# Rows of maxima: who copies them out, and on which queue their transfers are issued

## The diff under test

The copy of the transposed maxima from PSUM to `max_rows` goes from VectorE to ScalarE. ScalarE then waits for its own copy and issues the three transfers itself; the sync queue no longer issues them. What is copied and moved, the steps and the semaphores stay.

```diff
@@ scalar: unit
-            if kind not in ("v", "qk", "sum", "turn1", "turn2", "count", "up", "turnx") or (kind == "up" and u[4]):
+            if kind not in ("v", "qk", "sum", "maxrow", "turn1", "turn2", "count", "up", "turnx") or (kind == "up" and u[4]):
                 return
...
+            elif kind == "maxrow":
+                wait(act, max_loaded, 48 * (PAIRS * b + (u[1] - 1) % PAIRS + 1))
+                nc.scalar.copy(max_rows[:], w[0:2 * NT, 0:P]).then_inc(drained[k], 1)
+                wait_drained(act, seg, it, u)
+                for i in range(2):
+                    nc.scalar.dma_start(q_b[u[1] % 2][i][64:65, 0:HW].bitcast(F32).rearrange("p (a n) -> p a n", a=IMG),
+                                        max_rows[i * IMG:(i + 1) * IMG, :].bitcast(F32)).then_inc(max_loaded, 16)
+                nc.scalar.dma_start(both_qb[u[1] % 2][64:65, :, HW:TP].bitcast(F32),
+                                    max_rows[2 * IMG:2 * NT, 0:TP - HW].bitcast(F32)).then_inc(max_loaded, 16)
@@ vector: unit
-            if kind in ("v", "sum", "turn2", "count", "turnx"):
+            if kind in ("v", "sum", "maxrow", "turn2", "count", "turnx"):
                 return
...
-            elif kind == "maxrow":
-                wait(dve, max_loaded, 48 * (PAIRS * b + (u[1] - 1) % PAIRS + 1))
-                nc.vector.tensor_copy(max_rows[:], w[0:2 * NT, 0:P]).then_inc(drained[k], 1)
@@ sync: step
-                if u[0] == "maxrow":
-                    wait_then(wait_drained, sp, seg, it, u)
-                    for i in range(2):
-                        sp.dma_start(q_b[u[1] % 2][i][64:65, 0:HW].bitcast(F32).rearrange("p (a n) -> p a n", a=IMG),
-                                     max_rows[i * IMG:(i + 1) * IMG, :].bitcast(F32)).then_inc(max_loaded, 16)
-                    sp.dma_start(both_qb[u[1] % 2][64:65, :, HW:TP].bitcast(F32),
-                                 max_rows[2 * IMG:2 * NT, 0:TP - HW].bitcast(F32)).then_inc(max_loaded, 16)
```

## What the kernel has to compute

```python
q = jnp.einsum('bsd,hdk->bhsk', x, wq)
k = jnp.einsum('bsd,hdk->bhsk', x, wk)
v = jnp.einsum('bsd,hdk->bhsk', x, wv)
scores = jnp.einsum('bhsk,bhtk->bhst', q, k) / jnp.sqrt(jnp.asarray(K, x.dtype))
probs = jax.nn.softmax(scores, axis=-1)
o = jnp.einsum('bhst,bhtk->bhsk', probs, v)
```

## Where the time went without the edit

| | before |
|---|---|
| time, median of 3 (range) | 4751.49 us (4749.53 to 4752.29) |
| profiled execution: time, span | 4757.83 us, 4756.0 us |
| TensorE matmuls busy | 4492.7 us, 94% |
| VectorE busy | 3214.1 us, 68% |
| ScalarE busy | 2300.4 us, 48% |
| GpSimd busy | 2948.3 us, 62% |
| mean granted TensorE clock | 0.979 of full speed |
| all transfers on the DMA queues | 159.01 MB, mean 33 GB/s |

### One profiled run, no edit

One profiled execution on the slowest core, in us unless ns is written; L12 is line 12 of the kernel. 1 busy time (PEld: TensorE's weight loads), 2 busy tenths in 40 slices (PEclk: granted clock), 3 DMA queues, 4 the chain that ended last, 5 costly groups with the idle time before them and its releaser, 6 DMA issues.

```text
span 4756.0 us, 93178 instructions
## 1 busy us (share of the span) xinstructions
PE 4492.7 (94%) x26597; PEld 3327.0 (70%) x26597; DVE 3214.1 (68%) x7726; ACT 2300.4 (48%) x5640; POOL 2948.3 (62%) x1803
## 2 busy tenths in 40 slices
PE   5999999999999999999999999999999999999996
PEld 3667767677676776767677676776767777677765
DVE  5557667676675776667676675776667676676744
ACT  2555545445544545545545444555445455454441
POOL 0776666666666666666666666666666666666661
PEclk7999999999999999999999999999999999999998
DMA  2111111111101111111111111011011111111000
GB/s 52 34 33 40 31 30 39 36 28 33 43 26 39 29 32 41 29 34 39 33 31 33 34 34 39 25 33 44 24 39 38 30 34 33 31 37 38 19 19 18
DMA packets 157061, 159.01 MB, mean 33 GB/s; under 512 B 66576, under 2 KB 148359, under 8 KB 156551
## 3 DMA queue, kind: packets, MB, share of 16 engines
q1 hardware_dynamic: 156551, 152.68, 13.2%
HBM read 59.63 MB, written 19.65 MB: 17 GB/s over the span
## 4 chain that ended last, share of the span: by engine, by line
PE 77%; DMA 7%; issue 5%; DVE 4%; ACT 3%; POOL 2%; SPq 1%; DVEq 0%; ACTq 0%; POOLq 0%
PE o_ps L791 21%; PE work L688 12%; PE scores L772 11%; PE scores L774 10%; PE work L747 8%; PE work L680 4%; DMA q_b<-max_rows 4%; DMA sums<-inverse_rows 2%; PE work L708 2%; PE work L699 2%; PE work L731 2%; PE work L736 1%; DMA inverse_rows<-inv_cols 1%; ACT probs L877 1%; DVE part_max L935 1%
## 5 line engine op out<-in xcount | busy, mean ns | idle before, releaser
L1165 POOL TENSOR_TENSOR sums<-sums,probs 128x736 f32<-128x736 f32 (+3 forms) x1344 | 2363.2, 1758 | 840.4 <-ACT probs L877 783.1
L877 ACT ACTIVATE probs<-scores 128x368 f32<-128x368 f32 (+3 forms) x3456 | 1460.3, 475 | 1595.9 <-PE scores L774 1535.4
L935 DVE TENSOR_REDUCE part_max<-work 128x1 f32<-128x368 f32 (+3 forms) x3456 | 1655.9, 530 | 448.8 <-PE work L688 438.5
L772 PE MATMUL scores<-q_a,k_a 128*128 128x368 f32 (+3 forms) x3456 | 1193.9, 345 | 143.3 <-DMA q_b<-max_rows 62.7
L791 PE MATMUL o_ps<-probs,values 128*64 128x368 f32 (+1 forms) x6912 | 1224.8, 490 | 1.5 <-ACT probs L877 0.2
L774 PE MATMUL scores<-q_b,k_b 128*128 128x368 f32 (+3 forms) x3456 | 1146.0, 332 | 0.0
L688 PE MATMUL work<-k_a,q_a 128*128 128x368 f32 (+3 forms) x3456 | 928.5, 352 | 8.8 <-DMA q_a<-q_b 8.1
L791 PEld LDWEIGHTS o_ps<-probs,values 128*64 128x64 f32 (+1 forms) x6912 | 453.8, 139 | 541.1 <-issue 449.2
L772 PEld LDWEIGHTS scores<-q_a,k_a 128*128 128x128 f32 (+1 forms) x3456 | 635.5, 184 | 269.8 <-issue 128.1
L688 PEld LDWEIGHTS work<-k_a,q_a 128*128 128x128 f32 (+1 forms) x3456 | 594.7, 185 | 234.3 <-issue 209.2
L774 PEld LDWEIGHTS scores<-q_b,k_b 128*128 128x128 f32 (+1 forms) x3456 | 638.8, 185 | 17.4 <-issue 4.2
(11 more groups left out here) (183 smaller groups left out, 4499.2 us busy)
## 6 DMA issues: line engine op xcount, KB each, us to landing
sums<-inverse_rows SPq DMA_DIRECT2D x192, 184.0 KB
k_a<-k_a SPq DMA_DIRECT2D x128, 184.0 KB, 2.7
q_a<-q_b SPq DMA_DIRECT2D x128, 184.0 KB, 2.7
k_a<-k_a SPq DMA_DIRECT2D x64, 183.0 KB, 2.7
q_a<-q_b SPq DMA_DIRECT2D x64, 183.0 KB, 2.7
resid_rows<-heads_t SPq DMA_DIRECT2D x16, 576.0 KB, 6.1
h_out<-resid_rows SPq DMA_DIRECT2D x16, 576.0 KB, 8.2
heads_t<-in_pe_table_dram SPq DMA_DIRECT2D x16, 512.0 KB
```

The lines of the kernel that those rows point to most:

```text
L772: nc.tensor.matmul(o, k_a[p % 2][i][:, t * P:t * P + n], q_a[p % 2][i][:, c0:c0 + cw], start=True, stop=False)
L877: nc.scalar.activation(probs[0:n, slot(s), i, 0:cw], scores[0:n, h % SB, 0:cw], ACT.Exp, scale=DH ** -0.5).then_inc(probs_ready, 1)
L935: nc.vector.tensor_reduce(part_max[0:n, i * IMG + j if j < IMG else 2 * IMG + i, c:c + 1], w[0:n, 0:keys], AX.X, ALU.max).then_inc(drained ...
L1165: nc.gpsimd.tensor_tensor(acc, acc, probs[0:n, slot(s), :, 0:cw], ALU.add).then_inc(sums_done, 1)
```

## Timing with the edit

New time over old: 0.9977, so close to no change.

| | before | after |
|---|---|---|
| time, median of 16 runs (range) | 4752.86 us (4749.29 to 4755.11) | 4741.05 us (4735.51 to 4747.34) |
| ratio after to before, 95% interval | | 0.9977 (0.9969 to 0.9985) |
| span of the profiled execution | 4756.0 us | 4737.9 us |
| mean granted TensorE clock | 0.979 | 0.979 |

The kernel is 11.8 us faster, a third of the 37 us that were forecast.

A forecast was written before the change was run, and what follows sets the result against it. The prediction took TensorE, busy 94% of the span, to bound the kernel. It summed 4751 - 63 (waits removed) + 26 (ScalarE's hold) = 4714 us, 8 in 10 between 4685 and 4748 us.

The forecast's parts named there:

- The waits for the rows go: At a head pair's first scores, TensorE's waits for the three transfers out of max_rows, 62.7 us in 33, all counted as removed.
- On a queue of its own the last transfer doesn't stand behind the broadcast.: At the boundary shown, the third transfer out of max_rows, on ScalarE's queue, avoids the broadcast into sums that delayed its landing.
- 4 us of flight: Allowance for the last transfer out of max_rows: even 4 us would land it by 1649.6, when TensorE wanted it.
- ScalarE's hold: Copy and issues hold ScalarE 2.4 us plus drain before exponentials, 64 times; estimated 0.4 us of TensorE time each, 26 us.
- the idle time of one place: At the boundary read, ScalarE sat idle 2.20 us before the exponentials anyway, so only some tenths of its hold reach TensorE.
- One of the forecast's other ways: Milder failure: transfers still queue with the broadcast inside the DMA engines, the wait stays, about 4760 us; no separate chance given.

## Afterwards

### Why the forecast direction was right and its size wrong

The forecast was 4714 us: 63 us of waits removed, 26 us added by the work on ScalarE. The kernel went from 4752.86 to 4741.05 us, 11.8 us in place of 37 us. A "turn" here is the place where TensorE branches back to the head of the loop over items; "the rows" are the rows of maxima. The unit that moves them runs at steps 23, 51, 78 and 104 of an item's 108, and step 104 is just ahead of the turn.

**The main cause.** The change made two things happen in each item, and they almost cancel. It took away the waits for the rows ahead of the third and fourth head pairs, steps 54 and 81, in the loop (TensorE's total fell from 62.7 to 13.2 us). And it freed the sync queue at the end of each item, so that a broadcast of 184 KB and a load of 576 KB, issued 0.3 and 1.7 us behind TensorE's last matmul before, now went out 3.2 and 1.9 us ahead of it (at the turn read). At every turn a 16 KB packet of instructions starts after TensorE has stopped, and TensorE resumes 2.8 us after its start in both kernels. That packet now started 3.66 us after the stop instead of 0.53 us. TensorE's idle time at the turn rose from 3.32 to 6.49 us (medians), 13 times, 40.7 us in all. With the unit at step 104 alone put back to VectorE and the sync queue the kernel took 4694.3 us, and with that unit alone moved 4804.55 us, each against 4753.7 us. With all four units on ScalarE and only the sync queue made to wait at step 104 until the rows had landed it took 4699.85 us. The rows at step 104 stayed on ScalarE's queue in that run, so it is the early large transfers that cost, not the new queue. Holding back the load alone gave 4718.29 us and an idle time of 4.82 us: the load has a part, and the rest is left to the broadcast.

The Trainium skill, page "Runtime: NRT & Kernel Launch", section "Instruction fetch mechanics", says that a taken branch to a target outside the small window of loaded pages forces a DMA fetch before the engine can go on. The trace agrees: 3.32 us idle (median) at the turns, with a 16 KB packet starting 0.53 us into it.

**The waits for the rows go (counted: 62.7 us).** Right in kind: the two per item in the loop, 28 waits and 47.2 us, are gone. The waits at the first and the last item stayed in the main, 13.2 us, so 49.5 us came of the 62.7 us.

**"On a queue of its own the last transfer doesn't stand behind the broadcast."** Wrong. Issued on ScalarE's queue 0.25 us behind the broadcast, its packets started 4.1 us later, among the broadcast's; behind it on the same queue it had been 3.8 us, and with no broadcast issued before it 1.24 us. It landed in time because it was issued earlier, no longer behind the sync queue's wait for the store: 1.4 us after the copy of the maxima at the place read, against 3.5 us. The forecast had allowed 4 us of flight, so its conclusion held although its reason did not; that part is luck. With the rows on the sync queue but issued ahead of the broadcast the kernel took 4685.09 us, with 3.6 us of waits for them. The Trainium skill, page "DMA: Bandwidth & Descriptors", section "Issuing engines are not separate DMA queues", says that transfers started by different engines run on the same 16 DMA engines and interleave, and that a second issuing engine saves only issue time; the 4.1 us agree.

**ScalarE's hold, its time for the copy and the three issues (counted: 0.4 us at each of 64 places, 26 us).** The mechanism was right, the size too large. The three issues took 0.66, 0.66 and 0.59 us, near the 0.69, 0.69 and 0.59 us on the sync queue, but at steps 23, 51 and 78 the next instruction on ScalarE, a copy that has to wait for TensorE, started (but for the odd case) only 0.1 to 0.2 us behind them: the hold fell into time in which ScalarE would have been idle (2.10 us at the place read). At step 104 the next instruction was an exponential. TensorE's waits for exponentials grew by 4.2 us in all, 0.37 us at the step 104 shown. The forecast gave the idle time of one place, rightly, and then priced all four alike.

**The missing term.** This is the step that failed most: the sum held nothing for what else the sync queue would do once it was relieved, and the runs showed 40.7 us there. At the turn the unit's issues ended at 1787.79 us and the store followed at 1787.98, so the store, and the broadcast and the load behind it, could only move forward, and the wait named "issue" at the turn, 43.6 us in 13 pieces, stood in the same list of waits as the row that was counted. Three sizes missed: the waits removed by 13 us too much, the hold by 22 us too much, the turn by 41 us too little. The range of 4685 to 4748 us held the result because it was wide, not because the sum was sound. One of the forecast's other ways does not add up either: with the wait staying it gave about 4760 us, but its own 26 us for ScalarE make that 4777 us.

**What stays open.** The three terms explain 4.6 us of the 11.8 us. Between the two profiled executions, 18.1 us apart (the one before, 4757.83 us, lies above the range of the 16 runs), the rest is TensorE's busy time, 4492.7 against 4478.4 us for the same matmuls; 5.1 us of it lie in the last item, where the granted clock was 0.98 before and 0.99 after. No run was spent on that. Nor does a run tell where on its way a small packet is held up by the two transfers.

### What to carry to other kernels

When an issue is taken off a queue, write down what stood behind it and where that will now land: large transfers that move ahead of a loop's turn delay the instructions that an engine needs to branch back, here by 3 us a turn. Before a small urgent transfer gets a queue of its own, try to issue it ahead of the large one on the old queue: that gave 67 us here, against 12 us for the queue of its own (59 us where the issues ahead of the turn stayed on the old queue). Put the wait that fences large transfers off a loop's end where it costs nothing; one such wait was worth 41 us.

### What the runs showed of the hardware that was not expected

- A turn of the loop costs TensorE 3.3 us with no large transfer issued more than 0.6 us ahead of its stop (medians 3.19 to 3.33 us in four kernels), 4.82 us with a broadcast of 184 KB issued 3 us ahead, and 6.49 us with a load of 576 KB issued 1.9 us ahead as well.
- A transfer of two 312 B packets started 1.24 us after its issue with no broadcast of 184 KB before it. Issued 0.25 us behind one, on the other queue, it took 4.1 us; 2.2 us behind one, on the same queue, 3.8 us (medians of 16 at step 51).
- The first two issues of a unit took 657 ns on ScalarE's queue (median of 128), against 694 ns on the sync queue; the third took 592 ns on either.
